# Attention with a mixture of experts: two gate banks and two score banks, scatters in three groups, expert tiles over nine

## What was changed

The third score bank is given up, and its bank becomes a second one for gate and up; expert tile k uses bank k % 2. The down product y goes to the half of that bank where the gate was, so that `ps_x` holds turned tiles alone; the output projections alternate between the two gate banks. The waits of the units follow the buffers. Scatters are placed at every second step of groups 0 to 2, six a group, and the expert weights are loaded one group earlier. Expert tiles begin in group 3, eight a group, so that they still end with group 11, and the units of a tile are placed later after its start, in shares of the distance between tiles. Up to group 11 all twelve transfers of a group's stack are issued at the opening of the group, not two at each of its first six steps. In the output part the projections are placed later after the turning of the heads, for the last eight tiles sooner. `wait` and `sp.wait_ge` are the same wait where the value is above zero.

```diff
--- before.py
+++ after.py
@@ -494,9 +494,10 @@
 MAX_FROM = 9
 LAG = 2
 P_SETS = 3
-S_BANKS = 3
-FIRST_MOE = 4
+S_BANKS = 2
+FIRST_MOE = 3
 MOE_RING = 4
+SPREAD_FROM = 12
 CHUNK = 6
 
 
@@ -558,7 +559,7 @@
 GROUP_COUNT = sum(COUNTS)
 BEGINS = [GROUP_COUNT * n + sum(COUNTS[:s]) + COUNTS[s] * h / HG
           for n in range(GROUPS) for s in range(NS) for h in range(HG)]
-EXPERTS_PER_GROUP = 9
+EXPERTS_PER_GROUP = 8
 GAP = GROUP_COUNT / EXPERTS_PER_GROUP
 LAST_OUT = 8
 OUT_RING = 4
@@ -579,20 +580,21 @@
 OUT_GAP = (GROUP_COUNT * (GROUPS - 0.4) - FIRST_OUT) / (TILES - LAST_OUT)
 
 
-def out_slots(after):
-
-    starts = [FIRST_OUT + OUT_GAP * t for t in range(TILES - LAST_OUT)] + [
-        GROUP_COUNT * GROUPS - 120 * v for v in (12, 9, 6, 3, 0, -2, -4, -6)]
-    return {slot_at(v + 100 * after): t for t, v in enumerate(starts)}
-
-
-SLOT_LOAD, X_TURN, X_COPY = expert_slots(-1.6), expert_slots(0), expert_slots(0.06)
-UP = [expert_slots(v) for v in (0.25, 0.42, 0.59, 0.76)]
-GATE, SILU, INNER = expert_slots(0.82), expert_slots(0.92), expert_slots(1.05)
-H_TURN, H_COPY, DOWN = expert_slots(1.35), expert_slots(1.41), [expert_slots(v) for v in (1.66, 1.72)]
-Y_COPY, SEND = expert_slots(1.78), expert_slots(1.95)
+def out_slots(after, last=None):
+
+    last = after if last is None else last
+    return {**{slot_at(FIRST_OUT + OUT_GAP * t + 100 * after): t for t in range(TILES - LAST_OUT)},
+            **{slot_at(GROUP_COUNT * GROUPS - 120 * v + 100 * last): t
+               for t, v in enumerate((12, 9, 6, 3, 0, -2, -4, -6), TILES - LAST_OUT)}}
+
+
+SLOT_LOAD, X_TURN, X_COPY = expert_slots(-1.3), expert_slots(0), expert_slots(0.05)
+UP = [expert_slots(v) for v in (0.3, 0.48, 0.66, 0.84)]
+GATE, SILU, INNER = expert_slots(0.88), expert_slots(1), expert_slots(1.12)
+H_TURN, H_COPY, DOWN = expert_slots(1.5), expert_slots(1.55), [expert_slots(v) for v in (1.8, 1.9)]
+Y_COPY, SEND = expert_slots(1.95), expert_slots(2.1)
 OUT_LOAD, OUT_FIRST, OUT_BIASED, OUT_PRE, OUT_TURN, OUT_HIGH = (out_slots(v) for v in (-9, -1, -1, 1, 0, 0.5))
-OUT_LOW, OUT_PROJECT, OUT_TWO, OUT_RESULT, OUT_STORE = (out_slots(v) for v in (1.5, 3, 4.5, 5, 6))
+OUT_LOW, OUT_PROJECT, OUT_TWO, OUT_RESULT, OUT_STORE = (out_slots(*v) for v in ((1.5, 1), (4.5, 1.7), (6, 2.7), (6.5, 3), (7.5, 4)))
 
 
 def core_phase(nc, m, a, parts_dram, xn_dram, slots_dram, attn_dram, y_dram, out):
@@ -614,8 +616,8 @@
         xt, ht = sb("sx", [P, 2, KC, P]), sb("sh", [P, 2, KC, P])
         gate, silu, inner = sb("gate", [P, I]), sb("silu", [P, I]), sb("inner", [P, 2, I])
         ps_ring, ps_s, ps_o = ps("ps_ring", [P, 2, SW]), ps("ps_s", [P, S_BANKS, SW]), ps("ps_o", [P, SW])
-        ps_x, ps_gu = ps("ps_x", [P, SW]), ps("ps_gu", [P, SW])
-        ps_out = (ps_x, ps_gu)
+        ps_x, ps_gu = ps("ps_x", [P, SW]), ps("ps_gu", [P, 2, SW])
+        ps_out = (ps_gu[:, 0], ps_gu[:, 1])
         a_hi, a_lo = (sb(v, [P, 2, KC, P], F32R) for v in ("a_hi", "a_lo"))
         (scores_done, exp_done, masked, values_done, ring_done, ring_free, reduced, split, split_ready, copied,
          recip_ready, v_ready, heads_ready) = semaphores(
@@ -662,7 +664,7 @@
             (t - TILES + LAST_OUT) // OUT_RING + 1)
         LOADS = 16 * 2 * len(Q_PARTS)
         ROW_PAIRS = TILES // 2
-        SCATTERS = [(g, s) for g in range(FIRST_MOE) for s in DIAGONAL[1::2]]
+        SCATTERS = [(g, s) for g in range(FIRST_MOE) for s in range(0, NS, 2)][:ROW_PAIRS]
 
         @block.sync
         def _(sp):
@@ -727,11 +729,15 @@
             max_rows(0)
             for n in range(GROUPS):
                 for s in range(NS):
-                    if s < len(Q_PARTS) and n < GROUPS - 2:
-                        wait(sp, scores_done, HG * (NS * n + s))
+                    if s == 0 and n < SPREAD_FROM:
+                        wait(sp, scores_done, HG * NS * n)
+                        for part in range(len(Q_PARTS)):
+                            load_stack(sp, m, parts_dram, n + 2, part)
+                    if s < len(Q_PARTS) and SPREAD_FROM <= n < GROUPS - 2:
+                        sp.wait_ge(scores_done, HG * (NS * n + s))
                         load_stack(sp, m, parts_dram, n + 2, s)
-                    if 1 <= n < FIRST_MOE and s % 4 == 1 and (n, s) != (FIRST_MOE - 1, 9):
-                        load_expert(sp, a, 3 * (n - 1) + s // 4, w_moe[:, 3 * (n - 1) + s // 4], w_loaded)
+                    if n < FIRST_MOE and s % 4 == 1 and (n, s) != (FIRST_MOE - 1, 9):
+                        load_expert(sp, a, 3 * n + s // 4, w_moe[:, 3 * n + s // 4], w_loaded)
                     if s == 5 and n:
                         store_heads(n - 1, 1)
                     if (n, s) == (GROUPS - 1, 6):
@@ -845,7 +851,7 @@
             def gating(k):
                 act.wait_ge(gu_done, k + 1)
                 wait(act, silu_ready, k)
-                nc.scalar.activation(gate[:], ps_gu[:, :I], ACT.Tanh, scale=0.5).then_inc(gate_ready, 1)
+                nc.scalar.activation(gate[:], ps_gu[:, k % 2, :I], ACT.Tanh, scale=0.5).then_inc(gate_ready, 1)
 
             def copy_h(k):
                 act.wait_ge(h_turned, k + 1)
@@ -856,7 +862,7 @@
             def copy_y(k):
                 act.wait_ge(y_done, k + 1)
                 wait(act, y_sent[k % MOE_RING], 16 * (k // MOE_RING))
-                nc.scalar.activation(y_out[:, k % MOE_RING], ps_x[:, :C], ACT.Copy, scale=0.5).then_inc(y_copied, 1)
+                nc.scalar.activation(y_out[:, k % MOE_RING], ps_gu[:, k % 2, :C], ACT.Copy, scale=0.5).then_inc(y_copied, 1)
 
             def weigh_first(t):
                 r = t % OUT_RING
@@ -970,13 +976,13 @@
             def silus(k):
                 dve.wait_ge(gate_ready, k + 1)
                 wait(dve, inner_ready, k)
-                nc.vector.scalar_tensor_tensor(out=silu[:], in0=gate[:], scalar=1.0, in1=ps_gu[:, :I],
+                nc.vector.scalar_tensor_tensor(out=silu[:], in0=gate[:], scalar=1.0, in1=ps_gu[:, k % 2, :I],
                                                op0=ALU.add, op1=ALU.mult).then_inc(silu_ready, 1)
 
             def products(k):
                 dve.wait_ge(silu_ready, k + 1)
                 wait(dve, h_turned, k - 1)
-                nc.vector.scalar_tensor_tensor(out=inner[:, k % 2], in0=silu[:], scalar=2 * LIMIT, in1=ps_gu[:, I:],
+                nc.vector.scalar_tensor_tensor(out=inner[:, k % 2], in0=silu[:], scalar=2 * LIMIT, in1=ps_gu[:, k % 2, I:],
                                                op0=ALU.min, op1=ALU.mult).then_inc(inner_ready, 1)
 
             def low(t):
@@ -1069,7 +1075,7 @@
             def turn_x(k):
                 r = k % MOE_RING
                 pe.wait_ge(x_loaded[r], 16 * (k // MOE_RING + 1))
-                wait(pe, y_copied, k - 1)
+                wait(pe, h_copied, k - 1)
                 for c in range(KC):
                     last = nc.tensor.transpose(ps_x[:, c * P:(c + 1) * P], x_in[:, r, c * P:(c + 1) * P], m["ident"][:])
                 last.then_inc(x_turned, 1)
@@ -1078,18 +1084,15 @@
                 c, side = i % KC, i // KC
                 if i == 0:
                     pe.wait_ge(x_copied, k + 1)
-                    wait(pe, inner_ready, k)
-                last = nc.tensor.matmul(ps_gu[:, I * side:I * (side + 1)], xt[:, k % 2, c], w_moe[:, e, c, I * side:I * (side + 1)],
+                    wait(pe, y_copied, k - 1)
+                last = nc.tensor.matmul(ps_gu[:, k % 2, I * side:I * (side + 1)], xt[:, k % 2, c], w_moe[:, e, c, I * side:I * (side + 1)],
                                         start=c == 0, stop=c == KC - 1)
                 if i == len(UP) - 1:
                     last.then_inc(gu_done, 1)
 
             def turn_h(k):
                 pe.wait_ge(inner_ready, k + 1)
-                if k + 1 < MOE_TILES:
-                    pe.wait_ge(x_copied, k + 2)
-                else:
-                    pe.wait_ge(y_copied, k)
+                pe.wait_ge(x_copied, min(k + 2, MOE_TILES))
                 for c in range(KC):
                     last = nc.tensor.transpose(ps_x[:, C + c * P:C + (c + 1) * P], inner[:, k % 2, c * P:(c + 1) * P], m["ident"][:])
                 last.then_inc(h_turned, 1)
@@ -1097,7 +1100,7 @@
             def down(k, c, e):
                 if c == 0:
                     pe.wait_ge(h_copied, k + 1)
-                last = nc.tensor.matmul(ps_x[:, :C], ht[:, k % 2, c], w_moe[:, e, c, 2 * I:], start=c == 0, stop=c == KC - 1)
+                last = nc.tensor.matmul(ps_gu[:, k % 2, :C], ht[:, k % 2, c], w_moe[:, e, c, 2 * I:], start=c == 0, stop=c == KC - 1)
                 if c == KC - 1:
                     last.then_inc(y_done, 1)
 
@@ -1136,7 +1139,7 @@
                 if slot in X_TURN:
                     k = X_TURN[slot]
                     if k % CHUNK == 0:
-                        for j in [j for j in experts if j < k - 1]:
+                        for j in [j for j in experts if j < k - 2]:
                             del experts[j]
```

## The program it belongs to

```
x  = L0_attn_idx                              # (4, 1024, 256) float32
xn = layernorm(x)
# attention: 16 heads of 16, causal, with biases
q, k, v = split_heads(xn @ Wq + bq), split_heads(xn @ Wk + bk), split_heads(xn @ Wv + bv)
attn = softmax(where(causal, q @ k.T / 4, -inf)) @ v
attn = merge_heads(attn) @ Wo + bo
# experts: 8 of them, two chosen per token, hidden and inner width 256
top, selected = top_k(xn @ Wr, 2);  p = softmax(top)
for e in range(8):
    w_e = where(selected == e, p, 0).sum(-1)
    g = clip(silu(xn @ Wg[e]), -7, 7)
    ffn += ((g * (xn @ Wu[e])) @ Wd[e]) * w_e
out = x + attn + ffn
```

## The kernel as it stood

| what | value |
|---|---|
| time, median of 3 runs | 1128.59 us (1122.26 to 1131.12) |
| profiled execution, its own time / span | 1128.86 / 1127.2 us |
| mean granted clock of TensorE | 0.911 |
| PE, DVE, ACT, POOL busy | 892.1, 623.7, 525.7, 358.0 us |
| chain that ended last | PE 55%, DVE 9%, issue 7%, DMA 6%, ACT 4% |
| one exponential (L896), mean | 493 ns, x768 |

### One profiled run, no edit

The page is one execution under the profiler, slowest core; times in us unless marked ns, Lnnn a source line. Parts: engine busy times, 40 slices in busy tenths (PEclk is TensorE's granted clock), DMA queues, the critical chain, the costliest instruction groups (busy, mean ns, idle before and its releaser), DMA issues.

```text
span 1127.2 us, 17032 instructions
## 1 busy us (share of the span) xinstructions
PE 892.1 (79%) x5074; PEld 476.5 (42%) x5074; DVE 623.7 (55%) x1895; ACT 525.7 (47%) x1238; POOL 358.0 (32%) x460
## 2 busy tenths in 40 slices
PE   0778627787786888888888888888898888888875
PEld 0667501222222445445444545445455443334433
DVE  5666489666665555454544545545454556667312
ACT  1444400555554455444554445545454455556562
POOL 5344400644644122112222122211222213434454
PEclk9998955888988999899998999999999998889896
DMA  6677890568886412214122131322312226653442
GB/s 183 199 245 233 270 135 25 133 146 215 181 203 169 86 44 70 60 45 89 45 70 58 48 85 43 71 57 62 76 39 71 57 53 127 154 113 115 142 134 86
DMA packets 110949, 125.07 MB, mean 111 GB/s; under 512 B 30224, under 2 KB 87824, under 8 KB 110864
## 3 DMA queue, kind: packets, MB, share of 16 engines
q1 hardware_dynamic: 97680, 92.49, 34.5%
q0 software_dynamic: 8960, 27.34, 7.8%
q10 hardware_dynamic: 4224, 4.19, 1.2%
HBM read 71.35 MB, written 52.24 MB: 110 GB/s over the span
## 4 chain that ended last, share of the span: by engine, by line
PE 55%; DVE 9%; issue 7%; DMA 6%; ACT 4%; POOL 2%; SPq 1%; POOLq 0%; DVEq 0%; ACTq 0%
PE ps_gu L1082 12%; PE ps_o L1064 12%; PE ps_ring L1024 9%; PE ps_s L1050 9%; PE ps_x L1100 6%; DVE masked_out L917 3%; DMA slots_scratch<-rows,slot 3%; DVE neg_max L915 2%; PE ps_x L1094 2%; PE ps_x L1074 2%; DMA k_stack<-parts_scratch 2%; PE ps_gu L1130 1%; POOL slots_scratch L770 1%; DVE inner L979 1%; PE ps_ring L1034 1%
## 5 line engine op out<-in xcount | busy, mean ns | idle before, releaser
L896 ACT ACTIVATE prob<-ps_s 128x512 f32<-128x512 f32 (+3 forms) x768 | 359.6, 493 | 437.2 <-PE ps_s L1050 435.0
L917 DVE CUSTOM_DVE_ANT_0 masked_out<-ps_ring,mask_b 128x256 bf16<-128x256 f32 (+3 forms) x512 | 232.2, 488 | 178.9 <-PE ps_ring L1024 173.8
L1024 PE MATMUL ps_ring<-k_stack,q_stack 96*128 96x512 bf16 (+3 forms) x768 | 248.1, 358 | 59.6 <-DMA k_stack<-parts_scratch 30.4
L1050 PE MATMUL ps_s<-q_stack,k_stack 99*128 99x512 bf16 (+3 forms) x768 | 255.9, 348 | 1.4 <-ACT prob L896 0.8
L915 DVE TENSOR_REDUCE neg_max<-ps_ring 128x1 f32<-128x512 f32 x256 | 171.2, 689 | 149.7 <-PE ps_ring L1024 145.5
L1082 PE MATMUL ps_gu<-we,sx 128*128 x576 | 176.6, 402 | 44.7 <-DVE inner L979 37.8
L777 POOL DMA_INDIRECT y_scratch<-slot_out,slot_in x72 | 70.6, 980 | 332.1 <-ACT slot_out L859 312.6
L1064 PE MATMUL ps_o<-prob,v_ext 128*32 128x512 f32 (+3 forms) x1536 | 168.9, 514 | 3.0 <-ACT heads_out L837 1.6
L817 POOL TENSOR_SCALAR_AFFINE_SELECT prob<-prob 128x512 f32<-128x512 f32 x128 | 81.2, 639 | 222.3 <-ACT prob L896 221.4
L1024 PEld LDWEIGHTS ps_ring<-k_stack,q_stack 96*128 96x128 bf16 x768 | 72.8, 101 | 163.8 <-issue 48.6
L1082 PEld LDWEIGHTS ps_gu<-we,sx 128*128 128x128 f32 x576 | 100.4, 197 | 81.8 <-issue 65.5
(11 more groups left out here) (143 smaller groups left out, 1020.6 us busy)
## 6 DMA issues: line engine op xcount, KB each, us to landing
parts_scratch<-part SPq DMA_DIRECT2D x96, 128.0 KB, 2.9
q_stack<-parts_scratch SPq DMA_DIRECT2D x96, 128.0 KB, 3.5
k_stack<-parts_scratch SPq DMA_DIRECT2D x96, 128.0 KB, 3.8
slots_scratch<-we POOLq DMA_DIRECT2D x8, 1156.5 KB, 7.9
slot_in<-slots_scratch SPq DMA_DIRECT2D x72, 128.5 KB, 2.2
rows<-xn_scratch SPq DMA_DIRECT2D x32, 256.0 KB, 4.0
we<-y_scratch SPq DMA_DIRECT2D x32, 256.0 KB, 3.1
we<-in_x SPq DMA_DIRECT2D x8, 512.0 KB, 4.6
```

The lines of the kernel that those rows point to most:

```text
L896: nc.scalar.activation(prob[:, s % P_SETS, h, :w], ps_s[:, U % S_BANKS, :w], ACT.Exp, scale=SCALE).then_inc(exp_done, 1)
L917: last = nc.vector.tensor_tensor_reduce(masked_out[:, slot, w * r:w * (r + 1)], src[:, r], m["mask_b"][:, SW - w:], -1.0, -MASKED, ALU.add ...
L1024: last = nc.tensor.matmul(ps_ring[:, slot, w * r:w * (r + 1)], q_stack[:PR, n % STACKS, h + r, P * j:P * (j + 1)], k_stack[:PR, n % STACKS ...
L1050: nc.tensor.matmul(ps_s[:, U % S_BANKS, :w], k_stack[:SR, n % STACKS, h, P * i:P * (i + 1)], q_stack[:SR, n % STACKS, h, first:first + w], ...
```

## Timing with the edit

The kernel now needs 6.2% less time.

The kernel after took 1057.74 us, median of 4 runs (1052.79 to 1060.0), against 1127.28 us before, again of 4 runs: the ratio is 0.938, 95% interval 0.9327 to 0.9432, so 70 us were gained. The forecast was 1102 us in a range of 1078 to 1128. The profiled execution has a span of 1058.3 us at a mean granted clock of 0.925, where before it was 1127.2 us at 0.911. TensorE's busy time fell from 892.1 to 871.6 us for the same number of matmuls (5074).

What follows compares the result with a forecast made beforehand. TensorE was taken to bind: 199 us start + 145 for groups 0 to 2 + 524 for groups 3 to 11 = 868 against 890, so -22, and perhaps 5 at the end; about 1102 us, range 1078 to 1128.

Steps and rivals of the forecast that it cites:

- the two waits that were named: Groups 4 to 11: gate matmuls waiting 36.4 us for VectorE, x turning waiting 19.3 us for ScalarE; both go.
- the time of groups 3 to 11: Stage with expert tiles after the change: 484 us of TensorE work plus about 40 idle, 524 us.
- TensorE's work: Groups 3 to 11: 33 us of attention per group and 72 tiles at 2.6 us each, 484 us.
- idle time: TensorE idles 70 us in groups 4 to 11 before; about 40 us expected in groups 3 to 11 after.
- the score bank that is given up: All 16 groups: ScalarE's copies sometimes hold a score back; with new waits, 25 of 55.7 us kept back.
- The stage: Groups 4 to 11 before: 521 us, TensorE busy 451, ending at 890 us.
- The end: After group 11: the later projection slots give perhaps 5 us.
- only the banks would free the waits: Expert tiles: both waits go because gate banks alternate and y leaves x's bank; most of 55.7 us returns.
- Groups 0 to 2: Groups before expert tiles: 145 us, 48 a group, where groups 0 to 3 took 170 us.
- The loop through two row buffers: Groups 0 to 2: sixteen scatter pairs in three groups; two row buffers recycle slowly, DMA share already 0.75.
- the stacks at a group's opening would help: Groups 0 to 2: stacks come early, where late stacks took 5.8 us in the chain before.
- The rival way: Scatter loop keeps 10.6 us a pair, score banks eat the gain; ends near 1145 us; over 1% slower 0.11.

Runs made afterwards that it cites:

- the placing alone: Kernel before with scatters at every second step of groups 0 to 2, expert weights one group earlier, eight tiles a group from group 3; 1088.93 us.
- placing with nine tiles: Kernel of the placing alone, but with nine tiles a group as before, so tiles fill groups 3 to 10; 1146.64 us, ratio 1.0143.

## Looking back

### Why the prediction was wrong

The time that was forecast, 1102 us, is 44 us above the measured 1057.7, and the whole range, from 1078, lies above it. The direction and the two waits that were named were right: TensorE's wait for the product (36.4 us) and for the copy of y (19.3 us), both in the stage with expert tiles, are gone. The step that failed is the time of groups 3 to 11: TensorE's work there was added up as fixed, at the price that it had before, and some 40 us of idle time were put beside it.

The main cause of the outcome: in groups 4 to 11 of the kernel before TensorE lost 74 us to short waits, most of them between the units of a tile, and in their wake part of its clock (0.97, with ten falls to half). The change leaves 26 us of idle time in groups 3 to 11, no gap as long as 1 us, and full clock. Groups 3 to 11, which hold the same work of TensorE in both kernels, fell from 598 to 516 us; groups 0 to 2 rose from 127 to 151, and the rest fell from 205 to 194.

- **TensorE's work was taken as fixed.** With the right border of the stage (below) a tile costs (480 - 8 x 33) / 72 = 3.0 us, and the work of groups 3 to 11 comes to 9 x 33 + 72 x 3.0 = 513 us; measured were 489, 24 less. The granted clock of the stage was 0.97 before and 1.00 after, which is worth 0.03 x 554 = 17 us. That the gate matmuls fell from 402 to 387 ns is mostly the same effect, since those at full clock took 391 before. The rest of the 24 us was not taken apart. The new banks alone (461 us busy against 480, the same work) and the placing alone (clock 1.00) each brought the clock back.
- **The idle time was guarded too much.** Some 40 us of idle time were forecast, 26 were left. For the score bank that is given up, and for other new waits, 25 us were kept back. With two score banks alone the kernel took 1135.87 us, ratio 1.0049 (1.0008 to 1.0091), that is 5.5 us; scores waited 8.7 us for exponentials instead of 0.8.
- **The stage was read too short.** Groups 4 to 11 were said to take 521 us and to end at 890 us. They take 554 and end at 922 to 924. The border was never counted out, and 29 us of TensorE's work of that stage were put down to the output part, so that a tile was priced at 2.6 us instead of 3.0. With the right stage the same reasoning gives 199 + 145 + 9 x 33 + 72 x 3.0 + 40 = 897 for the end of group 11, a gain of 27 us in place of 22: for the forecast gain this error was worth only 5 us. It did hide how the forecast compares with the outcome. The end of group 11 was forecast at 868 us and came at 866, but that agreement is luck: the tile priced 29 us too low in all made up for the 31 us by which the corrected 897 is too high.
- **The sum.** Up to the end of group 11, 22 us of gain were forecast and 58 came: 5 from the border, 24 from TensorE's work, 14 from idle time and 1 from the start make up the difference, less 8 for groups 0 to 2 (153 us in the measured stretch, 145 forecast). The end gave 11 us instead of 5, at a clock of 0.93 instead of 0.87.
- **That only the banks would free the waits was wrong.** The step said that both waits go because gate banks alternate and y has another bank. The banks alone took 1083.55 us, 4.3% less. But the placing alone, with one gate bank, took 1088.93 us, 4.0% less, because at eight tiles a group the wait on the product is 18.9 us instead of 37.8, and the one on the copy of y 2.8 instead of 20.2. With nine tiles a group from group 3 the waits were as before (37.6 and 20.2 us) and the kernel took 1146.64 us. So the distance between tiles paid, not the earlier start. The two parts hardly add: banks and placing together, with the old positions (and the stacks at a group's opening), took 1080.18 us, 4.4% less. They remove the same waits, so that groups 3 to 11 fall by 66 us with both against 45 and 58 with one, and the placing costs some 20 us in groups 0 to 2 besides.
- **The units' positions were not priced at all** but for 5 us at the end. They are worth 1080.18 - 1057.74 = 22 us, some 14 to 16 of them in the tile groups, where the turned product no longer waits (17.5 to 0.4 us). The clock was full without them, so this part is idle time alone (41 to 26 us).
- **Groups 0 to 2 were about right**, 145 us forecast and 151 to 153 measured, where the kernel before took 127. The loop through two row buffers did bind, as was said: at worst rows landed 11 us after their issue, behind a scatter that took 9, and GpSimd held back masks, which cost TensorE 33.6 us. That the stacks at a group's opening would help was not borne out: with the stacks spread again the kernel took 1060.28 us, ratio 0.9374 (0.9342 to 0.9406), no difference from the 0.938 of the whole change.
- **The rival way** to a slower kernel, 170 us for groups 0 to 2 and 540 for the tile groups, did not come: they took 153 and 515 us.

What stays open: at eight tiles a group the distance grows and the tiles also stand differently against the short steps of the diagonal. The runs do not tell the two apart, nor the later start of the output projections that goes with eight tiles. Which of the new positions matter was not tried one by one. What a third score bank would bring beside two gate banks was not tried either: the page "PSUM — Partial Sum Buffer" of the Trainium skill, in "Specifications (TRN2)", gives eight banks per partition, and the kernel after uses them all (two ring, two score, one for the sums, one for turned tiles, two gate).

### What to carry to other kernels

Before a stage is priced, count its borders out from a unit that comes a fixed number of times in it; here a border that was 34 us off made a wrong forecast of the stage look right. Where units of several tiles are laid into a fixed order, a second buffer and a longer distance between tiles are two ways to remove the same wait: price them together, and move the units once the buffers allow it. Where the engine that binds has many waits of about a microsecond, look at its granted clock behind them: its work before the change may be dearer than it will be after, as 480 us became 461 for the same matmuls here.

### What the runs showed of the hardware

A gap of 1.42 us in TensorE's work, in 4 us of which it was busy 2.46, was followed by 4 us at a granted clock of 0.58. Not each such gap costs the clock. In the kernel with the banks alone TensorE waited 1.22 us for the copy of x in the same 4 us of the span, and the granted clock stayed full:

```profile
594.00:598.00 4.00, 2.78 (x21) 1.59 (x20) 2.38 (x8) 2.29 (x8) 1.61 (x2) 1.00 0.13 42
598.00:602.00 4.00, 4.00 (x26) 2.27 (x25) 2.62 (x9) 3.20 (x8) 0.68 (x1) 1.00 0.11 33
```

The columns are us, then busy time (count) of PE, PEld, DVE, ACT and POOL, granted clock, DMA share and GB/s. Over the runs the clock went with the long gaps and not with the idle time as a whole. In the stage with tiles (first exponentials of its first group and of the one behind it) the traces show:

| kernel | idle us | gaps of 1 us or more | falls to half clock | mean clock |
|---|---|---|---|---|
| before | 74 | 32 | 10 | 0.97 |
| placing with nine tiles | 74 | 32 | 12 | 0.96 |
| two score banks alone | 75 | 34 | 6 | 0.98 |
| banks alone | 49 | 10 | 1 | 1.00 |
| placing alone | 47 | 9 | 0 | 1.00 |
| after, positions put back | 41 | 0 | 0 | 1.00 |
| after | 26 | 0 | 0 | 1.00 |

Each of the 29 falls came shortly behind a gap of 1.3 us or more; the longest gap of the last two kernels is 0.83 us. Of the 76 gaps of that length 47 were followed by none. Gaps were counted from the ends and starts of TensorE's instructions. So the clock was full well before the idle time had gone, once most of the long gaps were. Each row is one execution, and no run was made to change the gaps alone.
